# The loop's end and attention's first steps: squares summed in a bank of their own, statistics of six batches moved into the steps, one batch's scores ahead of its neighbours' products, powers of -1/2 on GpSimd

## The edit

Six things change together.

- `earlier_squares` writes to `ps_dec[0]`, where it wrote to `ps_y[0]`, and runs right after the last `outputs`; `last_squares` comes behind the product of tile 2 for batch 0, where it came behind those of four batches. VectorE folds the earlier sums in as soon as they are there.
- `scores(0)` stands in front of the products of batch 7, where it stood behind them.
- The row statistics of batches 2 to 7 (`first_stats`) move from in front of attention to its steps 0 to 5, one each; the second addition of batch 7 moves into step 0, the mask's negation in front of the stage, and the normalization of batch 1 behind the additions of batches 3 and 4.
- For batches 2 to 7 of the first layer norm and for all of the second, the variance's epsilon and the power of -1/2 are made by GpSimd (`powers`), between two blocks of keys or behind the last weights; ScalarE's Sqrt and VectorE's reciprocal are left out there. Batches 0 and 1 of the first and all of the third layer norm keep them.
- `powers` is called after blocks 3, 7 and 24, and once behind `wd_sb`.
- VectorE waits for a semaphore of GpSimd (`pow1`, `pow2`) where it had made the inverse itself.

```diff
--- before.py
+++ after.py
@@ -136,6 +136,7 @@
 ...
+        minus_half = sb2("minus_half", [P, BATCH], F32)
 ...
@@ -407,6 +408,8 @@
 
             pool.wait_ge(S["ones_ok"], 1)
             gp.tensor_copy(ones_r[:, :], ones[:, :]).then_inc(S["ones_r_ok"], 1)
+            gp.memset(minus_half[:, :], -0.5).then_inc(S["half_ok"], 1)
+            pool.wait_ge(S["half_ok"], 1)
 
             def split_squares(g):
 
@@ -473,18 +476,35 @@
                 .then_inc(S["v_ok"], 1)
             pool.wait_ge(S["kbd_m"], 3)
             pool.wait_ge(S["k_in"], 16 * 2 * REP)
+
+            def powers(stage, cols):
+
+                pool.wait_ge(S[f"mv{stage}"], cols.stop)
+                gp.tensor_scalar(rstd[stage - 1][:, cols], mv[stage - 1][:, cols, 1], EPS, None, ALU.add)\
+                    .then_inc(S[f"eps{stage}"], 1)
+                pool.wait_ge(S[f"eps{stage}"], 1 + (cols.stop == BATCH))
+                gp.tensor_tensor(rstd[stage - 1][:, cols], rstd[stage - 1][:, cols], minus_half[:, cols], ALU.pow)\
+                    .then_inc(S[f"pow{stage}"], 1)
+
             for i in range(CHUNKS):
                 need(pool, S["s_ps"], 2 * i - 2)
                 gp.tensor_tensor(k_bd[i % 2][:, :, :],
                                  k_rep[:, i // KD, i % KD, :].unsqueeze(1).broadcast_to([P, REP, SEQ]),
                                  kbd_mask[:, 0, :].unsqueeze(2).broadcast_to([P, REP, SEQ]),
                                  ALU.mult).then_inc(S["kbd_ok"], 1)
+                if i == 3:
+                    powers(1, slice(2, HB))
+                if i == 7:
+                    powers(1, slice(HB, BATCH))
+                if i == 24:
+                    powers(2, slice(0, HB))
 
             pool.wait_ge(S["acc_ok"], BATCH * GROUPS)
             pool.wait_ge(S["o_ps"], 2 * BATCH * GROUPS)
             for m in range(MT):
                 wait_alone(pool, WD_IN[m % 2], 16 * (m // 2) + 16)
                 gp.tensor_copy(wd_sb[:, m, :], wd_raw[:, m % 2, :]).then_inc(S["wd_ok"], 1)
+            powers(2, slice(HB, BATCH))
 
 
         @block.scalar
@@ -701,7 +721,6 @@
 
             root(1, 0, slice(0, 2))
             keep_queries(0)
-            root(1, 1, slice(2, BATCH))
             act.wait_ge(S["g_ok"], 2 * TILES)
             for i in range(1, CHUNKS + 3):
                 if 0 <= i - 3 < CHUNKS:
@@ -714,8 +733,6 @@
                     keep_values((i - 6) // 2)
                 if i - 1 < CHUNKS:
                     exponentials(i - 1, 1)
-                if i == 23:
-                    root(2, 0, slice(0, HB))
                 if i in X2_STEPS:
                     x2_high(X2_STEPS.index(i), BACK_PS)
 
@@ -733,8 +750,6 @@
                     hidden(hf, m)
                     if hf == 0 and m == 0:
                         keep_values(2 * BATCH - 1)
-                    if hf == 0 and m == 3:
-                        root(2, 1, slice(HB, BATCH))
                     if hf == 0 and 6 <= m < 6 + HB:
                         x2_high(m - 6 + HB, ps_gate[m % 2])
                 for n in range(hf * HB, hf * HB + HB):
@@ -985,11 +1000,14 @@
                 dve.wait_ge(S["gacc_ok"], BATCH * (2 * GROUPS - 1) + b + 1)
                 row_stats(1, b)
 
+            dve.wait_ge(S["ss_early"], 1)
+            v.tensor_scalar(rstd_g[:, :], ps_dec[0][:, 0:BATCH], 1.0 / (TPG * P), EPS, ALU.mult, ALU.add)\
+                .then_inc(S["ss_part"], 1)
+            dve.wait_ge(S["m3_in"], 16)
+            v.tensor_scalar(mask_sb[:, :], mask_sb[:, :], -1.0, None, ALU.mult).then_inc(S["m3_neg"], 1)
+            dve.wait_ge(S["ss_part"], 1)
             dve.wait_ge(S["ss_ps"], GROUPS)
-            v.tensor_scalar(rstd_g[:, :], ps_y[0][:, 0:BATCH], 1.0 / (TPG * P), EPS, ALU.mult, ALU.add)\
-                .then_inc(S["ss_part"], 1)
-            dve.wait_ge(S["ss_part"], 1)
-            v.scalar_tensor_tensor(out=rstd_g[:, :], in0=ps_y[0][:, BATCH:2 * BATCH], scalar=1.0 / (TPG * P),
+            v.scalar_tensor_tensor(out=rstd_g[:, :], in0=ps_y[0][:, 0:BATCH], scalar=1.0 / (TPG * P),
                                    in1=rstd_g[:, :], op0=ALU.mult, op1=ALU.add).then_inc(S["rstd_v"], 1)
             dve.wait_ge(S["gacc_ok"], BATCH * (2 * GROUPS - 1))
             invert_group(GROUPS - 1)
@@ -1001,22 +1019,16 @@
             first_part(2)
             second_part(2)
             inverses(1, 0, first_two)
-            for n in range(2):
-                normed(1, n, acc[:, n, :]).then_inc(S["x1_ok"], 1)
-            for b in range(3, 6):
+            normed(1, 0, acc[:, 0, :]).then_inc(S["x1_ok"], 1)
+            for b in range(3, 5):
                 first_part(b)
                 second_part(b)
+            normed(1, 1, acc[:, 1, :]).then_inc(S["x1_ok"], 1)
+            first_part(5)
+            second_part(5)
             first_part(6)
             first_part(7)
-            first_stats(2)
             second_part(6)
-            first_stats(3)
-            second_part(7)
-            for b in range(4, BATCH):
-                first_stats(b)
-            variances(1, 1, others)
-            dve.wait_ge(S["m3_in"], 16)
-            v.tensor_scalar(mask_sb[:, :], mask_sb[:, :], -1.0, None, ALU.mult).then_inc(S["m3_neg"], 1)
             dve.wait_ge(S["m3_neg"], 1)
             dve.wait_ge(S["silu_ok"], conv_at(STEPS - 1) + 2)
             dve.wait_ge(S["tr_ok"], 2 * TILES)
@@ -1070,23 +1082,23 @@
                     keep_turned(i - 3)
                 if i < CHUNKS:
                     masked(i, 0)
+                    if i == 0:
+                        second_part(7)
                     masked(i, 1)
-                if i == 1:
-                    inverses(1, 1, others)
+                if i + 2 < BATCH:
+                    first_stats(i + 2)
                 if i % 2 == 0 and i >= 8:
                     n = (i - 8) // 2
                     if n % 2:
                         batch_done(n // 2)
                     else:
                         attended(n // 2, 0)
-                    if n == BATCH - 1:
-                        variances(2, 0, first_half)
                 if (i + 1) % KD == 0 and (i + 1) // KD + 1 < BATCH:
                     b = (i + 1) // KD + 1
-                    dve.wait_ge(S["mv1"], b + 1)
+                    dve.wait_ge(S["pow1"], 1 + b // HB)
                     normed(1, b, acc[:, b, :]).then_inc(S["x1_ok"], 1)
                 if i == 24:
-                    inverses(2, 0, first_half)
+                    dve.wait_ge(S["pow2"], 1)
                 if i + 2 in X2_STEPS:
                     b = X2_STEPS.index(i + 2)
                     normed(2, b, acc[:, b, :]).then_inc(S["x2_ok"], 1)
@@ -1115,9 +1127,8 @@
                         attended(BATCH - 1, 0)
                     if m == 2:
                         batch_done(BATCH - 1)
-                        variances(2, 1, second_half)
                     if m == 4:
-                        inverses(2, 1, second_half)
+                        dve.wait_ge(S["pow2"], 2)
                     if m in (4, 5):
                         for b in range(2 * m - 4, 2 * m - 2):
                             normed(2, b, acc[:, b, :]).then_inc(S["x2_ok"], 1)
@@ -1259,16 +1270,17 @@
             def earlier_squares(t):
 
                 pe.wait_ge(S["sq_add"], 2 * t)
+                for b in range(BATCH):
+                    mm = pe.matmul(ps_dec[0][:, b:b + 1], sq_acc[:, b * SEQ:(b + 1) * SEQ], ones[:, 0:1],
+                                   start=True, stop=True)
+                mm.then_inc(S["ss_early"], 1)
+
+            def last_squares(t):
+
+                pe.wait_ge(S["sq_ok"], 2 * t + 2)
                 pe.wait_ge(S["g_lo_ok"], 2 * t + 1)
                 for b in range(BATCH):
-                    pe.matmul(ps_y[0][:, b:b + 1], sq_acc[:, b * SEQ:(b + 1) * SEQ], ones[:, 0:1],
-                              start=True, stop=True)
-
-            def last_squares(t):
-
-                pe.wait_ge(S["sq_ok"], 2 * t + 2)
-                for b in range(BATCH):
-                    mm = pe.matmul(ps_y[0][:, BATCH + b:BATCH + b + 1],
+                    mm = pe.matmul(ps_y[0][:, b:b + 1],
                                    sq_tmp[:, b // HB, (b % HB) * SEQ:(b % HB + 1) * SEQ], ones[:, 0:1],
                                    start=True, stop=True)
                 mm.then_inc(S["ss_ps"], 1)
@@ -1332,13 +1344,16 @@
             pe.wait_ge(S["xdt_ok"], 2 * t + 2)
             last_products((3,), (0, 1))
             outputs(t, 1)
+            earlier_squares(t)
             pe.wait_ge(S["wo_lo_ok"], t)
-            last_products((0, 1, 2, 3), (2,))
-            earlier_squares(t)
+            last_products((0,), (2,))
             last_squares(t)
+            last_products((1, 2, 3), (2,))
             pe.wait_ge(S["wo_lo_ok"], t + 1)
-            last_products((0, 1, 2, 3), (3,))
+            last_products((0, 1), (3,))
             pe.wait_ge(S["g_lo_ok"], 2 * t + 2)
+            last_products((2, 3), (3,))
```

(11 more changed lines are left out.)

## The program it belongs to

```python
# part 1: state-space mixer, 128 heads of 64, 8 groups of 1024 channels
g  = y * silu(gate)                                  # (8, 128, 8192)
gg = g.reshape(b, s, 8, 1024)
gg = gg * rsqrt(mean(gg * gg, axis=-1) + 1e-5)       # one rstd for each group and token
x  = layernorm(x + (gg.reshape(b, s, 8192) * norm_w) @ out_proj_w.T)
# part 2: attention of 32 heads of 16, 8 key/value heads, keys = values = ctx
x  = layernorm(x + softmax(q k^T / 4 + mask) v)      # q = x
# part 3: feed-forward, 1792 wide
x  = layernorm(x + (silu(x Wg^T) * (x Wu^T)) Wd^T)
```

## Baseline

| what | value |
|---|---|
| time, median of 3 runs | 1655.9 us (1655.17 to 1656.36) |
| the profiled execution | 1657.49 us, span 1655.7 us |
| TensorE busy | 1620.0 us, 98% |
| VectorE busy | 1194.6 us, 72% |
| ScalarE busy | 950.9 us, 57% |
| GpSimd busy | 963.0 us, 58% |
| granted TensorE clock, mean | 0.994 of full speed |
| chain that ended last | TensorE 87%, VectorE 9%, ScalarE 1% |

### Profiler output for the unedited kernel

The page is one execution under the profiler, slowest core; times in us unless marked ns, Lnnn a source line. Parts: engine busy times, 40 slices in busy tenths (PEclk is TensorE's granted clock), DMA queues, the critical chain, the costliest instruction groups (busy, mean ns, idle before and its releaser), DMA issues.

```text
span 1655.7 us, 25594 instructions
## 1 busy us (share of the span) xinstructions
PE 1620.0 (98%) x9120; PEld 1273.1 (77%) x9120; DVE 1194.6 (72%) x2366; ACT 950.9 (57%) x1584; POOL 963.0 (58%) x727
## 2 busy tenths in 40 slices
PE   9999999999999999999999999999999998889998
PEld 7788888888888888888888888888888885444646
DVE  7767687767876786768686868586858679996433
ACT  6765376546744583558364837383738365995231
POOL 2977487657856694659474948494938563331000
PEclk9999999999999999999999999999999999999999
DMA  5432133213422241224131423141314172000000
GB/s 195 150 102 86 49 112 125 77 58 102 134 65 70 89 134 58 89 87 132 51 102 59 134 75 103 48 143 58 123 45 134 57 106 107 1 20 20 13 14 26
DMA packets 76547, 138.85 MB, mean 84 GB/s; under 512 B 6786, under 2 KB 13954, under 8 KB 76164
## 3 DMA queue, kind: packets, MB, share of 16 engines
q1 hardware_dynamic: 76420, 137.21, 26.2%
HBM read 134.55 MB, written 2.63 MB: 83 GB/s over the span
## 4 chain that ended last, share of the span: by engine, by line
PE 87%; DVE 9%; issue 1%; ACT 1%; DMA 1%; POOL 0%; SPq 0%; DVEq 0%; ACTq 0%; POOLq 0%
PE ps_hs L248 7%; PE ps_hs L250 7%; PE ps_hs L249 7%; PE ps_y L1197 7%; PE ps_gate L249 7%; PE ps_gate L248 7%; PE ps_gate L250 7%; PE ps_hs L1205 7%; PE ps_hs L1207 6%; PE ps_hs L1206 6%; PE ps_gate L1183 4%; PE ps_y L1483 3%; PE ps_hs L1445 3%; PE ps_dec L1445 3%; DVE conv L765 2%; DVE pr L1030 2%
## 5 line engine op out<-in xcount | busy, mean ns | idle before, releaser
L765 DVE SCALAR_TENSOR_TENSOR conv<-ps_hs,cw,conv 128x508 f32<-128x508 f32 (+2 forms) x432 | 320.3, 742 | 31.4 <-ACT conv L530 20.2
L394 POOL TENSOR_TENSOR cum_bc<-cum_bc,neg_cum 128x1024 f32<-128x1024 f32 x128 | 247.5, 1934 | 10.8 <-DMA cum_bc<-cum_scratch 0.2
L248 PE MATMUL ps_hs<-x_hi,w_hi 128*128 128x512 f32 x576 | 231.6, 402 | 0.0
L250 PE MATMUL ps_hs<-x_hi,w_lo 128*128 128x512 f32 x576 | 225.3, 391 | 0.0
L249 PE MATMUL ps_hs<-x_lo,w_hi 128*128 128x512 f32 x576 | 224.5, 390 | 0.0
L248 PE MATMUL ps_gate<-x_hi,w_hi 128*128 128x512 f32 x576 | 224.5, 390 | 0.0
L249 PE MATMUL ps_gate<-x_lo,w_hi 128*128 128x512 f32 x576 | 224.4, 390 | 0.0
L250 PE MATMUL ps_gate<-x_hi,w_lo 128*128 128x512 f32 x576 | 224.4, 390 | 0.0
L1205 PE MATMUL ps_hs<-wo_hi,g_hi 128*128 128x512 f32 x488 | 192.6, 395 | 1.9 <-DVE g_acc L877 1.1
L1206 PE MATMUL ps_hs<-wo_lo,g_hi 128*128 128x512 f32 x488 | 190.7, 391 | 0.0
L1207 PE MATMUL ps_hs<-wo_hi,g_lo 128*128 128x512 f32 x488 | 190.6, 391 | 0.0
(11 more groups left out here) (172 smaller groups left out, 3330.8 us busy)
## 6 DMA issues: line engine op xcount, KB each, us to landing
cum_bc<-cum_scratch SPq DMA_DIRECT2D x128, 512.0 KB, 4.1
w_raw<-w_in SPq DMA_DIRECT2D x145, 256.0 KB, 4.6
wo_raw<-w_out SPq DMA_DIRECT2D x64, 256.0 KB, 4.9
g_acc<-x_t SPq DMA_DIRECT2D x4, 512.0 KB, 5.6
acc<-x_nat SPq DMA_DIRECT2D x1, 2048.0 KB, 10.0
k_rep<-ctx_t SPq DMA_DIRECT2D x8, 256.0 KB, 12.6
out<-y_out SPq DMA_DIRECT2D x8, 256.0 KB, 2.0
wg_sb<-w_gate SPq DMA_DIRECT2D x1, 1792.0 KB, 16.9
```

What stands on the lines that cost most here:

```text
L248: eng.matmul(ps, whi, xhi, start=(k == 0), stop=False)
L250: return eng.matmul(ps, wlo, xhi, start=False, stop=(k == n - 1))
L394: gp.tensor_tensor(part, part, start.broadcast_to([P, 2, HB, SEQ]), ALU.add).then_inc(S["bc_ok"], 1)
L765: v.scalar_tensor_tensor(out=dst, in0=src, scalar=cw[:, at, TAPS - 1 - n:TAPS - n], in1=dst, op0=ALU.mult, op1=ALU.add).then_inc(S["tap"], 1)
```

## A guess before measuring

VectorE was taken to work almost without a gap up to the first masked scores, then VectorE and ScalarE, both nearly full. 2.6 us kept by step 6 plus 1.6 for the roots made 4.2: 1651.7 us, range 1649.0 to 1655.2.

## Timing with the edit

Run time stayed within half a per cent, down by 0.15%.

The changed kernel takes 1654.7 us (median; 1652.0 to 1657.8), the one before, timed beside it, 1657.6 us. The ratio is 0.9985, 95% interval 0.9979 to 0.9992: faster by 2.5 us, with 1.3 to 3.5 us inside the interval. Timed again beside another experiment it was 0.9978 (0.9968 to 0.9988), 1653.1 us against 1657.3 us.

The account below looks back on a forecast made before the run.

Parts of the forecast that it names:

- main mechanism: Before the first masked scores: six statistics, an addition, variances and mask's negation leave VectorE, about 5.8 us; 2.6 kept by step 6.
- the one for the second layer norm's roots: Step 23: the square root leaves ScalarE with two table loads of 1.28 us and 0.2 us; 1.6 of 2.8 us counted.
- the one for the sums of squares: End of the loop: starting the sums earlier frees VectorE sooner, same TensorE work ahead of batch 0's product; only 0.4 us.
- what the statistics cost the steps: Steps 0 to 5: six statistics return, 4.8 us, and the addition 0.75; step 6 near 1398.2, against 1400.80 before.
- the same loads in the feed-forward part: Feed-forward part: the square root's table loads stand behind a full TensorE, so leaving them out gains nothing.
- The exponentials' table load: Before the first masked scores: the 1.28 us load, which ended after them, goes into the wait.
- the forecast's way to a slower kernel: GpSimd's powers late for waiting steps, three times some 2 us, loaded VectorE gives the rest back: about 1659.5 us; slower 0.08.

## Review

### Why the prediction was right, and where its steps were off

The prediction was 4.2 us faster, 1651.7 us. The kernel is faster by 2.5 us (ratio 0.9985, interval 0.9979 to 0.9992; 0.9978 when timed again), at 1654.7 us, inside the range that was given. The 4.2 us were counted from 1655.9 us; timed beside the changed kernel, the one before takes 1657.6 us. Direction and main mechanism were right. Of the terms, the one for the second layer norm's roots was too large, the one for the sums of squares came out with the other sign in the two profiled executions, and what the statistics cost the steps was counted too high.

**The main cause is the six batches' statistics.** They stood in a stretch in which only VectorE works, and now stand in attention's steps. With the statistics and one addition put back in front, all else as changed, the ratio to the kernel before went from 0.9985 to 0.9995, 1.7 us slower, with intervals that overlap (0.9979 to 0.9992 and 0.9986 to 1.0004); it is the traces that show the cause. In them, the stretch from VectorE's first use of a last product to the first masked scores went from 20.84 to 14.87 us, and steps 0 to 8 from 21.48 to 24.26 us: 6.0 us won, 2.8 us paid, 3.2 us kept. VectorE had been busy 31.0 of 35.4 us in the first steps; it took the added work into its idle time as far as that went. With the statistics and the addition alone put back, the two stretches together are 2.6 us longer than in the changed kernel's first trace and 2.2 us longer than in its second; the rest of the 3.2 us, 0.56 us, is what the mask's negation, the variances and inverse that left VectorE and the scores put in front of batch 7's products give together. None of those was measured alone.

The prediction forecast 5.8 us won in front of the steps, 3.6 us paid by the time that step 6 begins, and 2.2 us kept. What was kept fits, but in part by luck. It added up six steps of 3.2 us (masking, one copy, statistics) and an addition of 0.75 us, which makes 19.95 us, and used 18.8 us. The trace has 17.83 us from the first masked scores (1381.54) to the copy that opens step 6 (1399.37), because only three copies lie between them:

```profile
1389.67 0.66 DVE L1051 COPY pr_t<-ps_gate 128x512 f32<-128x512 f32 x1
...
1393.18 0.68 DVE L1051 COPY pr_t<-ps_gate 128x512 f32<-128x512 f32 x1
...
1396.29 0.66 DVE L1051 COPY pr_t<-ps_gate 128x512 f32<-128x512 f32 x1
```

The steps' cost also hangs on the clock. Steps 0 to 8 as changed took 24.26 us in three traces at full clock (the changed kernel, the sums put back, the table loaded early) and 24.9 us in two with some 3.5 us at 0.50. The kernel before has only a trace with some 5.5 us at 0.50 in them, 21.48 us; ScalarE had no gap in it (35.37 of 35.40 us busy in the first twelve steps), so nothing shows that the low clock made it longer, but no trace of it at full clock exists.

**The roots moved to GpSimd are worth 1.15 us, not 1.6.** Step 22 to 27 went from 18.64 to 18.25 us and step 27 to 28 from 4.09 to 3.33 us. With the second layer norm's roots put back on ScalarE both returned (18.64 and 4.08 us) and the kernel was 1.2 us slower by the ratios. ScalarE had looked full (56.3 of 59 us busy), yet less than half of its 2.8 us counted, and most of the delay came to light only in step 27, where the way leads over ScalarE's copy of x2 and VectorE's low part behind it. TensorE's wait for that, before and after:

```profile
1478.20 0.63 PE L1401 MATMUL ps_y<-ident,pvs 128*128 128x128 f32 x4 [1.83 <-DVE x_lo L1065]
```

```profile
1475.74 0.63 PE L1416 MATMUL ps_y<-ident,pvs 128*128 128x128 f32 x4 [1.09 <-DVE x_lo L1077]
```

That the same loads in the feed-forward part cost nothing was right (154.85 us to the end before, 154.90 after, 154.89 with the roots back).

The Trainium skill, page "ScalarE: Activation LUTs", section "What ACT_TABLE_LOAD costs", puts a switch of table at about 1.28 us of load and 1.38 us of drain. The trace agrees with the load (1.28 us) and not with the drain: the root starts 0.01 us behind the end of its load (1461.28 after 1459.99 and 1.28).

**The step that missed is that of the sums of squares.** The prediction held that batch 0's last product has the same TensorE work in front of it, and so VectorE's first use of a last product comes 0.4 us sooner. The work is the same, its time is not. In six of the eight traces TensorE's granted clock falls to 0.50 (1.2 GHz) in this stretch, during the last 16 one-column matmuls of the sums or right behind them, and a 512-column matmul then starts every 0.43 us and not every 0.23 us. With the sums late, about half of the low stretch fell behind batch 0's product (three of its seven microseconds); with the sums early, nearly all of it lies in front. Counted from the last `g_lo`, the low part of the last gated tile, to the first use of a product, the old order took 5.60 us at full clock and 6.70 us with the low stretch, the new one 4.79 us and 7.83 us (6.38 with a shorter one). So the early sums win 0.8 us where the clock holds (one trace of each order), and lose 1.1 us in the profiled executions of before and after. With the sums alone put back the ratio was 0.9977 (0.9963 to 0.9990), with the sums early but batch 0's product right behind them 0.9966 (0.9952 to 0.9979), against 0.9978 (0.9968 to 0.9988) for the changed kernel beside the latter. Those intervals overlap, so whether the early sums win or lose by the times stays open; that VectorE idled for the product is shown, since with batch 0 first the stretch fell to 3.69 us.

**The exponentials' table load.** The prediction held that the load of ScalarE's table for the exponentials would fall into the wait for the first scores. It is still behind the first masked scores (1383.86 against 1381.54 us), because ScalarE first has to copy the second queries. It does not matter: with the table loaded early by one added exponential of a single column, the first real one came 1.36 us sooner and steps 0 to 8 took 24.26 us either way.

**GpSimd's powers** were the forecast's way to a slower kernel: they might come late for the steps that wait for them. VectorE never waits for a power in the changed kernel's trace. A power of 128x4 takes 1.04 us and one of 128x2 0.73 us, and GpSimd itself waits for the statistics first. So blocks of keys behind them come late: TensorE waits for keys 1.9 us in the first eight steps and 0.75 us in a later one, shown here, and never in attention before:

```profile
1458.41 0.23 POOL L483 TENSOR_SCALAR rstd<-mv 128x4 f32<-128x4 f32 x1 [5.40 <-DVE mv L964]
1458.72 1.04 POOL L486 TENSOR_TENSOR rstd<-rstd,minus_half 128x4 f32<-128x4 f32 x1
...
1460.87 1.13 PE L1379 MATMUL ps_dec<-k_bd,q_t 64*128 64x512 f32 x4 [0.75 <-POOL k_bd L491]
```

No loss shows in the steps: the five around it (22 to 27) still take 18.25 us, less than before, and steps 8 to 22 take 48.72 us against 48.73.

**Against the clock of the profiles.** The two spans differ by 3.8 us, more than the median ratio gives. 1.5 us of that stand between step 31 and the feed-forward part (10.76 and 9.28 us), where the trace before has the clock at 0.50 for a while; a second trace of the changed kernel has 10.76 us there as well. The loop ahead of the change took 1358.1 us in one trace and 1358.8 in the other. Without both, and with the sums, the parts give 3.2 us for the first trace (6.0 less 2.8, plus 1.15, less 1.1) and 4.2 us for the second (0.3 plus 2.8 plus 1.1); the timed 2.5 us, with 1.3 to 3.5 in the interval, and 3.6 us by the second ratio lie near them. That the second sum equals the forecast's 4.2 us is chance: its terms differ from the forecast's 0.4, 2.2 and 1.6.

Part of what was timed goes with the granted clock too. In the second timing the executions of the kernel before had a mean granted clock of 0.9950, those of the changed kernel 0.9962. Where the two had the same clock (0.994, 0.996 and 0.997) the changed kernel was 2.6 to 2.9 us faster, with one to five executions on each side; the rest, about 1 us, went with the higher clock.

### What to carry to other kernels

Work moved out of a stretch that one engine runs alone into steps that it shares is worth the idle time that it finds there, here about half of it: add up that engine's instructions for each step, and take whichever engine has no gap left as the new bound. Making a value early helps only if its first consumer's other operand is early too; after moving the sums, the product of the first batch has to move in front as well. Where the granted clock falls in some executions ahead of a product that another engine waits for, as it did here around the one-column matmuls, price the stretch at either clock.

### What the runs showed of the hardware

The same order of TensorE's instructions, 32 one-column matmuls in two sets of 16 (1.95 us for a set at full clock, 2.52 us where the clock fell during it) with products between and behind them, ran at full clock in one execution and at 0.50 in another: from the last `g_lo` to the first use of a product 4.79, 6.38 and 7.83 us. A single profile shows only one of these cases. The same holds further on: 3 us at 0.50 between step 28 and step 31 went with 0.8 to 1.0 us more (12.44 us against 11.47 to 11.62), and a low stretch between step 31 and the feed-forward part with 1.5 us more (10.76 against 9.28 us). The time from the start of the span to the end of the loop, of nearly the same instructions, differed between traces by 3.7 us (1356.16 to 1359.90 us), more than the whole effect of the change; the two longest are the ones with some microseconds at 0.50 in the first 62 us, the rest of the spread stays open. The stretches behind it, cut at events, repeat to 0.15 us where the clock is full and the instructions are the same (steps 0 to 8: 24.26 us in three kernels, steps 8 to 22: 48.71 to 48.73 us in all).
